# Attention maxima: masked tiles signalled singly, one transpose, and a lead of one and a half head groups instead of two

## The chip, the cores and the metric

The kernel runs on one core of one Trainium2 chip. The metric is the device time of one execution in microseconds (us); the kernel before takes 3792.62 us, the median of three runs.

## The reference

One block of a vision transformer on 16 images: pixel unshuffle and a two-layer token network, causal attention with 16 heads of width 16 over 1024 tokens, and a quantized feed-forward network. The change touches attention alone:

```python
q, k, v = (proj(q_heads), proj(k_heads), proj(v_heads))     # heads of width 16
scores = jnp.einsum('bhqd,bhkd->bhqk', q, k) * scale
causal = jnp.triu(jnp.ones((S, S), bool), k=1)
scores = jnp.where(causal, -jnp.inf, scores)
attn = jax.nn.softmax(scores, axis=-1)
out = jnp.einsum('bhqk,bhkd->bhqd', attn, v)
```

The softmax needs the largest allowed score of each query before the exponentials.

## The kernel before, in words

`phase_attention` (the second of the kernel's stages) works through 64 steps: 16 images times 4 head groups of 4 heads. The steps of an image are unrolled, the images are a hardware loop. Every score is computed twice.

**The maxima** (called A here). With queries on the partitions, TensorE computes 38 tiles of at most 128 x 512 scores for a head group (`a_pair`, L864); VectorE reduces each to its maxima (`maxima`, L795). Tiles come in pairs, e = 0 and 1: e = 0 uses rows 0 to 47 of the array, e = 1 rows 64 to 111, so the two of a pair lie in different halves of the array's rows. A tile on the diagonal gets the causal mask by two small matmuls of a mask pattern (L894), which stand in the same half with 64 rows. Per step there are 8 full pairs and 11 masked ones: 8 with one block (256 to 512 columns wide, here 384 or 512), 2 of 2x256 and 1 of 4x128. Tiles go round three PSUM banks (`ps_a`, `t % NA`); each matmul of a new tile waits on `a_read` until VectorE has read the tile that was in its bank (`before`, L581). VectorE waits on `a_ready`, a counter.

**The way of the maxima into the scores.** POOL negates the maxima and splits each into three bf16 parts (`cut_max`, L690, five operations). TensorE transposes them in eight matmuls (`turn`, L899), ACT copies the 12 x 1024 result to `mrow` (`turn_out`, L732), and SP sends it by two DMAs into spare rows of the queries (`max_rows`, L611). So the score matmul of the next step subtracts the maximum by itself.

**The scores proper** (B). Keys are on the partitions, in 12 units per step (`scores`, L941): unit u takes one block of 128 keys; units 0 to 3 belong to the first 512 queries (512, 384, 256 and 128 columns), 4 to 11 to the second (512 five times, then 384, 256, 128). ACT takes the exponential (L748) from the two banks of `ps_s`, POOL masks the diagonal blocks (units 0 to 3 and 8 to 11, L713), and the value product (`values`, L925) for a unit comes two units later (`LAG`). ACT copies the finished output of 512 queries (L757), SP stores it.

**The order on TensorE** is written out by hand. In each unit come: one or two score matmul groups, in units with two groups the first A pair of the unit, in unit `TURN_AFTER` the transposes, then the values of two units before, and then the unit's other A pairs. Which pairs belong to which unit says `A_SLOTS` (f full, w one masked block, b several):

```python
for kinds in ("fw", "f", "f", "b", "fw", "fw", "fw", "fw", "fw", "ww", "b", "b")
```

The A tiles in the units of step n are those of step n + 2; so the tiles of steps 0 and 1 are computed ahead of the loop, and the last two steps have none. In these, VectorE quantizes the weights of the next stage and TensorE turns them (`turn_weights`).

Of the kernel before, what the change touches and what calls it, by code (L numbers as in the profile page):

```python
# [449 lines left out]
def phase_attention(nc, S):  # L450
# [42 lines left out]
    with ExitStack() as ctx:  # L493
# [91 lines left out]
        def by_half(tile):  # L585

            return tile[:].rearrange("p q (e j) -> p q e j", e=2)
# [10 lines left out]
        def _(sp):  # L598
# [12 lines left out]
            def max_rows(k, at):  # L611

                sp.wait_ge(s_read, at + 3)
                for e in range(2):
                    row = HALF * e + SR
                    sp.dma_start(qst[k][row:row + PARTS].bitcast(F32).rearrange("a j n -> a (j n)"),
                                 mrow[2 * PARTS * e:2 * PARTS * e + 2 * PARTS, :]).then_inc(rows_in[k], 16)
# [5 lines left out]
            def body(b, last):  # L623
                for k in range(G):
# [39 lines left out]
        def _(pool):  # L664
# [25 lines left out]
            def cut_max(n, k):  # L690
# [7 lines left out]
                nc.gpsimd.tensor_copy(mpart[:, :, :, 0, :], by_half(nmax)).then_inc(neg, 1)  # L698
                pool.wait_ge(neg, 4 * n + 2)
                nc.gpsimd.tensor_tensor(by_half(mrest), by_half(nmax), mpart[:, :, :, 0, :],  # L700
                                        ALU.subtract).then_inc(neg, 1)
                wait_alone(pool, passed, neg, 4 * n + 3)
                nc.gpsimd.tensor_copy(mpart[:, :, :, 1, :], by_half(mrest)).then_inc(neg, 1)
                pool.wait_ge(neg, 4 * n + 4)
                nc.gpsimd.tensor_tensor(mpart[:, :, :, 2, :], by_half(mrest), mpart[:, :, :, 1, :], ALU.subtract)\
# [25 lines left out]
        def _(act):  # L731
            def turn_out(at, bank, before):  # L732
# [4 lines left out]
                nc.scalar.copy(mrow[:], ps_s[0:PARTS * HG, bank, 0, :].bitcast(BF16)).then_inc(s_read, 1)  # L737
# [125 lines left out]
        def _(pe):  # L863
            def a_pair(n, k, t):  # L864
# [12 lines left out]
                last = [None, None]  # L877
                for x, (q, i, at, kc, w) in enumerate(parts):
                    for e in range(2):
                        if x == 0 and not (isinstance(n, int) and n == 0 and t + e < NA):  # L880
                            pe.wait_ge(a_read, len(A_TILES) * n + before(t + e) + 1)
                        rows = slice(HALF * e, HALF * e + SR)
                        last[e] = nc.tensor.matmul(banks[e][:, at:at + w],  # L883
                                                   qst[k][rows, i, P * q:P * q + P],
                                                   kst[k][rows, i, CH * kc:CH * kc + w], start=x == 0, stop=kind == "full",
                                                   skip_group_check=True)
                if kind != "full":
                    copies = CH // wide if j is None else 1
                    for half in range(2):
                        for e in range(2):  # L890
                            rows = slice(HALF * e, HALF * e + HALF)
                            at = wide - P + HALF * half
                            out = banks[e][:, 0:copies * wide].rearrange("p (s n) -> p s n", s=copies)[:, :, at:at + HALF]
                            last[e] = nc.tensor.matmul(out, pick[rows, half, :], mask[rows, half, 0:copies, :],  # L894
                                                       start=False, stop=True, skip_group_check=True)
                for e in range(2):
                    last[e].then_inc(a_ready, 1)

            def turn(at, bank, n):  # L899
# [3 lines left out]
                rows = ps_s[0:PARTS * HG, bank, 0, :].bitcast(BF16)  # L903
# [860 lines left out]
```

## Time and profile before

| | |
|---|---|
| median of 3 runs (lowest, highest) | 3792.62 us (3789.71, 3795.55) |
| the profiled execution: time, span | 3796.67 us, 3794.9 us |
| attention stage, first tile read to last value product | 1077.9 to 2966.4 us |
| busy over the span: TensorE, VectorE, ACT, POOL | 92%, 76%, 54%, 35% |
| the reduction of A tiles on VectorE (L811) | 2432 x 657 ns |
| exponentials on ACT (L748) | 1280 x 936 ns |
| TensorE: A products (L883), masks (L894) | 3072 x 417 ns, 2816 x 210 ns |
| TensorE: scores (L920), values (L936), transposes (L905) | 3072 x 389 ns, 6144 x 508 ns, 8 a step |

PE is TensorE's matmul, PEld its weight load, DVE is VectorE. Matmuls overlap, so that counts times means are more than the busy time. In an order of time a line gives start and length in us, the engine, the program line and operation, output and input, the count of instructions merged into it, and in brackets how long the engine was idle before and what ended that.

### The profile page before, as it was taken

What the parts mean: (1) busy time and instruction counts of PE and PEld (TensorE: products, weight loads), DVE (VectorE), ACT (ScalarE), POOL (GpSimd) and SP (SyncE); (2) the same over time, 40 slices, a digit from 0 to 9 for tenths busy, and PEclk for the clock granted to TensorE, in tenths of its full rate; (3) what the DMA queues carried; (4) which work ended last, traced back from release to release, by engine and by line L of the source; (5) the groups of instructions that cost most, each with busy time, mean ns of one, the idle gap of its engine ahead of it and who ended that gap; (6) DMA issues with size and microseconds to landing.
All of it is one profiled execution on the core that took longest, in us unless ns stands there. A gap on an engine that the chain in (4) does not pass through costs nothing. (4 is left out here: it accounts for less than half of the span.)

```text
span 3794.9 us, 84239 instructions
## 1 busy us (share of the span) xinstructions
PE 3489.9 (92%) x25896; PEld 2137.5 (56%) x25896; DVE 2902.8 (76%) x5346; ACT 2063.4 (54%) x2694; POOL 1310.3 (35%) x1753
## 2 busy tenths in 40 slices
PE   8999999999859999999999999999999898687998
PEld 7888888888734444444444444444443687233443
DVE  6666666666557787888888888788787598797998
ACT  2333333333206676676666676666666322786776
POOL 3444444444302212212212212222222244564776
PEclk9999999999959999999999999999999999898999
DMA  2333333333364454454454454455452686000333
GB/s 102 133 133 133 133 133 133 133 133 133 122 128 99 96 104 86 93 107 86 94 100 92 90 100 96 88 100 98 89 98 55 205 287 227 0 0 11 111 111 122
DMA packets 186542, 416.54 MB, mean 110 GB/s; under 512 B 22792, under 2 KB 41096, under 8 KB 185864
## 3 DMA queue, kind: packets, MB, share of 16 engines
q1 hardware_dynamic: 186352, 413.59, 42.8%
q8 instruction: 169, 2.77, 0.3%
q14 instruction: 21, 0.17, 0.0%
HBM read 223.81 MB, written 184.55 MB: 108 GB/s over the span
## 5 line engine op out<-in xcount | busy, mean ns | idle before, releaser
L811 DVE TENSOR_REDUCE p_mx<-p_ps_a 128x1 f32<-128x512 f32 (+3 forms) x2432 | 1468.0, 657 | 380.9 <-PE p_ps_a L894 209.5
L748 ACT ACTIVATE p_prob<-p_ps_s 128x1024 f32<-128x1024 f32 (+2 forms) x1280 | 1145.2, 936 | 581.4 <-PE p_ps_s L920 581.3
L883 PE MATMUL p_ps_a<-p_k,p_q 48*128 48x512 f32 (+3 forms) x3072 | 810.0, 417 | 74.5 <-DMA p_v<-scratch_v 28.5
L713 POOL TENSOR_SCALAR_AFFINE_SELECT p_prob<-p_prob 128x512 f32<-128x512 f32 x512 | 325.1, 635 | 1432.5 <-ACT p_prob L748 1429.3
L883 PEld LDWEIGHTS p_ps_a<-p_k,p_q 48*128 48x128 f32 x3072 | 376.7, 189 | 744.3 <-DVE p_mx L811 642.6
L936 PE MATMUL p_ps_o<-p_prob,p_v 128*32 128x512 f32 (+3 forms) x6144 | 673.7, 508 | 34.3 <-ACT p_osb L757 33.7
L920 PE MATMUL p_ps_s<-p_q,p_k 64*128 64x512 f32 (+3 forms) x3072 | 505.2, 389 | 21.8 <-ACT p_mrow L737 13.9
L920 PEld LDWEIGHTS p_ps_s<-p_q,p_k 64*128 64x128 f32 x3072 | 265.8, 190 | 81.6 <-ACT p_mrow L737 33.8
L1383 PE MATMUL p_ps_gu<-yt,wgt 128*128 (+3 forms) x768 | 235.0, 388 | 70.9 <-DVE p_z L1492 33.4
L365 PE MATMUL p_ps_y<-p_w2h,p_gh 128*128 128x256 f32 x1024 | 289.4, 283 | 0.4 <-DVE p_gl L290 0.4
L366 PE MATMUL p_ps_y<-p_w2l,p_gh 128*128 128x256 f32 x1024 | 286.6, 280 | 0.0
L367 PE MATMUL p_ps_y<-p_w2h,p_gl 128*128 128x256 f32 x1024 | 286.6, 280 | 0.0
L190 ACT ACTIVATE p_g<-p_ps_h,p_b 128x512 f32<-128x512 f32 x256 | 176.3, 689 | 192.7 <-PE p_ps_h L367 186.5
L1383 PE MATMUL p_ps_gu<-yt,wut 128*128 (+3 forms) x768 | 231.2, 383 | 0.0
L894 PE MATMUL p_ps_a<-p_mask,p_pick 64*128 64x64 bf16 (+2 forms) x2816 | 220.5, 210 | 0.0
L936 PEld LDWEIGHTS p_ps_o<-p_prob,p_v 128*32 128x32 f32 x6144 | 126.1, 109 | 167.5 <-issue 122.1
L365 PE MATMUL p_ps_h<-p_xh,p_w1h 128*128 128x512 f32 x512 | 202.3, 395 | 11.2 <-DVE p_xl L282 11.2
L366 PE MATMUL p_ps_h<-p_xl,p_w1h 128*128 128x512 f32 x512 | 202.6, 396 | 0.0
L367 PE MATMUL p_ps_h<-p_xh,p_w1l 128*128 128x512 f32 x512 | 201.1, 393 | 0.0
L367 PEld LDWEIGHTS p_ps_y<-p_w2h,p_gl 128*128 128x128 f32 x1024 | 195.0, 190 | 0.0
L366 PEld LDWEIGHTS p_ps_y<-p_w2l,p_gh 128*128 128x128 f32 x1024 | 193.8, 189 | 1.3
L365 PEld LDWEIGHTS p_ps_y<-p_w2h,p_gh 128*128 128x128 f32 x1024 | 193.0, 189 | 2.0 <-DVE p_gl L290 0.6
(174 smaller groups left out, 5480.8 us busy)
## 6 DMA issues: line engine op xcount, KB each, us to landing
scratch_qkr<-p_qk SPq DMA_DIRECT2D x128, 512.0 KB, 2.8
p_q<-scratch_qkr SPq DMA_DIRECT2D x384, 128.0 KB, 4.3
p_k<-scratch_qkr SPq DMA_DIRECT2D x384, 128.0 KB, 5.4
scratch_h<-p_h SPq DMA_DIRECT2D x64, 512.0 KB, 3.5
scratch_v<-p_vsb SPq DMA_DIRECT2D x32, 1024.0 KB, 5.6
p_v<-scratch_v SPq DMA_DIRECT2D x64, 512.0 KB, 6.7
scratch_o<-p_osb SPq DMA_DIRECT2D x128, 256.0 KB, 5.7
p_o<-scratch_o SPq DMA_DIRECT2D x32, 1024.0 KB, 7.1
```

The costliest lines, as they stand in the source:

```text
L190: nc.scalar.activation(g[:, k, :], ps_h[:, k % 2, :], ACT.Gelu, bias=b1[:, k:k + 1]).then_inc(gelu_done, 1)
L365: nc.tensor.matmul(out, lh, rh, start=start, stop=False, **kw)
L366: nc.tensor.matmul(out, lh, rl, start=False, stop=False, **kw)
L367: return nc.tensor.matmul(out, ll, rh, start=False, stop=stop, **kw)
L713: nc.gpsimd.affine_select(out=part, in_=part, compare_op=ALU.is_ge, fill=0.0, base=0, pattern=[[0, HG], [1, P]], channel_multiplier=-1).th ...
L748: nc.scalar.activation(prob[u % NP][:, heads[0]:heads[-1] + 1, c0:] .rearrange("p (j e) n -> p e j n", e=2), ps_s[:, pair_bank(k, at), :, ...
L811: nc.vector.tensor_reduce(dst, src, AX_X, ALU.max).then_inc(a_read, 1)
L883: last[e] = nc.tensor.matmul(banks[e][:, at:at + w], qst[k][rows, i, P * q:P * q + P], kst[k][rows, i, CH * kc:CH * kc + w], start=x == 0, ...
L894: last[e] = nc.tensor.matmul(out, pick[rows, half, :], mask[rows, half, 0:copies, :], start=False, stop=True, skip_group_check=True)
L920: last = nc.tensor.matmul(ps_s[:, pair_bank(k, pair_at(u, tail) + half), e, at:at + CH - c0], kst[k][rows, j, P * kb:P * kb + P], qst[k][r ...
L936: last = nc.tensor.matmul(ps_o[32 * hh:32 * hh + VW, c0:], vst[k][:, kb // 4, kb % 4, hh, :], prob[u % NP][:, hh, c0:], start=first, stop= ...
L1383: last = nc.tensor.matmul(ps_gu[0:m, pair, j, :], w[:, k, t * P:t * P + m], xq[:, n, k, :], start=k == 0, stop=k == KT - 1)
```

## The change

Four things change. (1) `a_pair` issues a tile with its masks as a whole, e = 0 first, then e = 1; before, products and masks of the two alternate. Each tile's last matmul raises `a_ready`, before and after. (2) The split maxima lie in `mpart` as 96 columns, and `turn` is one transpose of 128 x 96 instead of eight of 128 x 12; `mrow` becomes 96 x 128, and each of the two DMAs reads 48 rows of 512 bytes. (3) The tiles of a head group start in unit 6 of the step two before and go on in units 0 to 5 of the step before (`A_START`, `A_ORDER`): the lead is one and a half steps. Ahead of the loop stand the 38 tiles of step 0 and 20 of step 1. (4) For this, `cut_max` moves on POOL from between the masks of units 0 and 1 to before that of unit 8, the turn from unit 5 to unit 7, and on SP the rows for the maxima go behind the store of the first output.

```diff
-    A_TILES = [(*slot, e) for slots in A_SLOTS for slot in slots for e in range(2)]
-    A_FIRST = [2 * sum(len(slots) for slots in A_SLOTS[:u]) for u in range(UNITS)]
-    TURN_AFTER = 5
+    A_START = 6
+    A_ORDER = [(A_START + i) % UNITS for i in range(UNITS)]
+    A_TILES = [(*slot, e) for u in A_ORDER for slot in A_SLOTS[u] for e in range(2)]
+    A_FIRST = [2 * sum(len(A_SLOTS[v]) for v in A_ORDER[:A_ORDER.index(u)]) for u in range(UNITS)]
+    TURN_AFTER = 7
...
-        mpart = sb("mpart", [P, 8, 2, PARTS, 2], BF16)
+        mpart = sb("mpart", [P, 2, PARTS, 2, 8], BF16)
...
-        mrow = sb("mrow", [PARTS * HG, 2 * CH])
+        mrow = sb("mrow", [PARTS * HG * 8, P])
...
+                    store(b, k, 0)
                     if not (last and k == 3):
                         max_rows((k + 1) % G, pair(4 * b + k, TURN_AT))
-                    store(b, k, 0)
...
-                        if u == 1 and not (last and k == 3):
+                        if u == UNITS - 4 and not (last and k == 3):
                             cut_max(n + 1, (k + 1) % 4)
...
-                nc.scalar.copy(mrow[:], ps_s[0:PARTS * HG, bank, 0, :].bitcast(BF16)).then_inc(s_read, 1)
+                nc.scalar.copy(mrow[:], ps_s[0:PARTS * HG * 8, bank, 0, :].bitcast(BF16)[:, 0:P]).then_inc(s_read, 1)
...
-                last = [None, None]
-                for x, (q, i, at, kc, w) in enumerate(parts):
-                    for e in range(2):
-                        if x == 0 and not (isinstance(n, int) and n == 0 and t + e < NA):
-                            pe.wait_ge(a_read, len(A_TILES) * n + before(t + e) + 1)
-                        rows = slice(HALF * e, HALF * e + SR)
-                        last[e] = nc.tensor.matmul(banks[e][:, at:at + w],
...
+                for e in range(2):
+                    if not (isinstance(n, int) and n == 0 and t + e < NA):
+                        pe.wait_ge(a_read, len(A_TILES) * n + before(t + e) + 1)
+                    rows = slice(HALF * e, HALF * e + SR)
+                    for x, (q, i, at, kc, w) in enumerate(parts):
+                        last = nc.tensor.matmul(banks[e][:, at:at + w], qst[k][rows, i, P * q:P * q + P],
...
+                    if kind != "full":
+                        rows = slice(HALF * e, HALF * e + HALF)
+                        for half in range(2):
...
+                            last = nc.tensor.matmul(out, pick[rows, half, :], mask[rows, half, 0:copies, :],
+                                                    start=False, stop=True, skip_group_check=True)
+                    last.then_inc(a_ready, 1)
...
-                for qb in range(8):
-                    last = nc.tensor.transpose(rows[:, P * qb:P * qb + P],
-                                               mpart[:, qb].rearrange("p e a j -> p (e a j)"), ident[:])
-                last.then_inc(s_ready, 1)
+                nc.tensor.transpose(ps_s[0:PARTS * HG * 8, bank, 0, :].bitcast(BF16)[:, 0:P],
+                                    mpart[:].rearrange("p e a j q -> p (e a j q)"), ident[:]).then_inc(s_ready, 1)
...
-                a_b, a_k = (b, k + 2) if k < 2 else (b + 1, k - 2)
-                ahead = not (last and k >= 2)
+                ahead = 2 if u >= A_START else 1
+                a_b, a_k = (b, k + ahead) if k + ahead < G else (b + 1, k + ahead - G)
...
-                for t in range(0, len(A_TILES), 2):
+                for t in range(0, A_FIRST[0] if k else len(A_TILES), 2):
```

On TensorE, unit 7 before (scores, a full pair, the values of unit 5, a masked pair of 512 columns):

```order
L914 REGISTER_ALU
L920 MATMUL p_ps_s<-p_q,p_k 128x512 x2
L881 REGISTER_ALU
L883 MATMUL p_ps_a<-p_k,p_q 128x512
L881 REGISTER_ALU
L883 MATMUL p_ps_a<-p_k,p_q 128x512
L936 MATMUL p_ps_o<-p_prob,p_v 32x512 x4
L881 REGISTER_ALU
L883 MATMUL p_ps_a<-p_k,p_q 128x512
L881 REGISTER_ALU
L883 MATMUL p_ps_a<-p_k,p_q 128x512
L894 MATMUL p_ps_a<-p_mask,p_pick 128x64 x4
```

The same unit in the change (from the full pair on):

```order
L885 MATMUL p_ps_a<-p_k,p_q 128x512
L882 REGISTER_ALU
L885 MATMUL p_ps_a<-p_k,p_q 128x512
L900 REGISTER_ALU
L901 MATMUL p_ps_s<-p_ident,p_mpart 96x128
L931 MATMUL p_ps_o<-p_prob,p_v 32x512 x4
L882 REGISTER_ALU
L885 MATMUL p_ps_a<-p_k,p_q 128x512
L893 MATMUL p_ps_a<-p_mask,p_pick 128x64 x2
L882 REGISTER_ALU
L885 MATMUL p_ps_a<-p_k,p_q 128x512
L893 MATMUL p_ps_a<-p_mask,p_pick 128x64 x2
```

The transpose (L901) now stands between the full pair and the values, once; the masks of the first tile stand ahead of the second tile's product. On POOL, the operations on the maxima (`nmax`, `mrest`, `mpart`) in the change, between the masks of the probabilities for units 3 and 8:

```order
L715 AFFINE_SELECT p_prob<-p_prob 128x4x128
L53 REGISTER_ALU
L695 TENSOR_SCALAR p_nmax<-p_mx 128x32
L53 ISA
L700 CAST p_mpart<-p_nmax 128x2x16
L701 REGISTER_ALU
L702 TENSOR_TENSOR p_mrest<-p_nmax,p_mpart 128x4x8
L53 REGISTER_ALU
L705 CAST p_mpart<-p_mrest 128x2x16
L706 REGISTER_ALU
L707 TENSOR_TENSOR p_mpart<-p_mrest,p_mpart 128x2x16
L53 REGISTER_ALU
```

Before, this block stood between the masks of units 0 and 1; its operations are the same, with other strides.

## Rows read from the trace of the kernel before

**Rows 1.** Steady stretch: length; busy PE, PEld, DVE, ACT, POOL; granted clock; DMA share, GB/s.
```profile
2000.00:2100.00 100.00, 93.37 (x858) 43.63 (x858) 80.50 (x137) 67.54 (x82) 23.46 (x50) 1.00 0.48 91
```

**Rows 2.** The ACT cast of the maxima in the loop: durations in ns, first and last start.
```profile
L737 ACT CAST p_mrow<-p_ps_s x62: 984/985/1001, 1153.2 to 2899.6; 12x1024 f32<-12x1024 bf16 x62
```

**Rows 3.** Order of time in unit 7 of one step.
```profile
2018.53 0.78 PE L920 MATMUL p_ps_s<-p_q,p_k 64*128 64x512 f32 x4
...
2019.34 0.18 PEld L883 LDWEIGHTS p_ps_a<-p_k,p_q 48*128 48x128 f32 x1 [0.23 <-DVE p_mx L811]
2019.77 1.07 PE L936 MATMUL p_ps_o<-p_prob,p_v 128*32 128x512 f32 x8
...
2020.76 0.49 PE L883 MATMUL p_ps_a<-p_k,p_q 48*128 48x512 f32 x2
2021.10 0.23 PE L894 MATMUL p_ps_a<-p_mask,p_pick 64*128 64x64 bf16 x4
...
2021.37 0.69 DVE L811 TENSOR_REDUCE p_mx<-p_ps_a 128x1 f32<-128x512 f32 x1 [0.43 <-PE p_ps_a L894]
```

**Rows 4.** Order of time: a masked pair of unit 4, and one ahead of the loop.
```profile
2012.80 0.23 PE L894 MATMUL p_ps_a<-p_mask,p_pick 64*128 64x64 bf16 x2
2012.87 0.48 PE L920 MATMUL p_ps_s<-p_q,p_k 64*128 64x512 f32 x1
2013.00 0.23 PE L894 MATMUL p_ps_a<-p_mask,p_pick 64*128 64x64 bf16 x2
...
1099.29 0.86 PE L894 MATMUL p_ps_a<-p_mask,p_pick 64*128 64x64 bf16 x3
1100.20 1.29 DVE L811 TENSOR_REDUCE p_mx<-p_ps_a 128x1 f32<-128x512 f32 x2 [0.37 <-PE p_ps_a L894]
```

**Rows 5.** Order of time: the turn in unit 5.
```profile
2013.06 0.71 PE L920 MATMUL p_ps_s<-p_q,p_k 64*128 64x512 f32 x3
...
2014.73 0.56 PE L905 MATMUL p_ps_s<-p_ident,p_mpart 128*12 128x128 bf16 x7 [0.38 <-ACT p_prob L748]
2015.07 0.31 PE L936 MATMUL p_ps_o<-p_prob,p_v 128*32 128x128 f32 x3
...
2015.47 0.98 ACT L737 CAST p_mrow<-p_ps_s 12x1024 f32<-12x1024 bf16 x1
...
2016.04 1.02 DVE L811 TENSOR_REDUCE p_mx<-p_ps_a 128x1 f32<-128x384 f32 x2 [0.58 <-PE p_ps_a L894]
```

**Rows 6.** Order of time: the first full pair of unit 0.
```profile
2002.85 1.10 PE L883 MATMUL p_ps_a<-p_k,p_q 48*128 48x512 f32 x2 [0.26 <-DVE p_mx L811]
2003.44 0.18 PEld L883 LDWEIGHTS p_ps_a<-p_k,p_q 48*128 48x128 f32 x1 [0.41 <-DVE p_mx L811]
```

**Rows 7.** Order of time: the first values behind each copied output, units 2 and 6.
```profile
2007.45 1.07 PE L936 MATMUL p_ps_o<-p_prob,p_v 128*32 128x512 f32 x8 [0.56 <-ACT p_osb L757]
...
2017.18 0.16 PEld L936 LDWEIGHTS p_ps_o<-p_prob,p_v 128*32 128x32 f32 x8 [0.29 <-ACT p_osb L757]
```

**Rows 8.** Before the loop: VectorE by stretch (busy, clock, DMA), by line; turn; scores.
```profile
1105.10:1117.20 12.10, 10.28 (x18) 0.50 0.88 135
1117.20:1132.40 15.20, 12.48 (x21) 0.50 0.00 0
...
L811 DVE TENSOR_REDUCE p_mx<-p_ps_a 128x1 f32<-128x512 f32 (+3 forms) x38 | 22.8, 656 | 24.9 <-PE p_ps_a L883 20.6 <-PE p_ps_a L894 4.3
...
1130.99 1.02 PE L905 MATMUL p_ps_s<-p_ident,p_mpart 128*12 128x128 bf16 x8
1132.05 1.00 ACT L737 CAST p_mrow<-p_ps_s 12x1024 f32<-12x1024 bf16 x1 [67.21 <-PE p_ps_s L905]
...
1136.57 1.22 PE L920 MATMUL p_ps_s<-p_q,p_k 64*128 64x512 f32 x4 [4.56 <-DMA p_q<-p_mrow]
```

**Rows 9.** Order of time: the last cast of the maxima.
```profile
2926.53 1.00 ACT L737 CAST p_mrow<-p_ps_s 12x1024 f32<-12x1024 bf16 x1
```

**Rows 10.** By line: the longest of POOL's five operations on the maxima (count, busy, mean ns, idle).
```profile
L700 POOL TENSOR_TENSOR p_mrest<-p_nmax,p_mpart 128x32 f32<-128x32 f32 x54 | 13.6, 253 | 4.6
```

More of the change, by code:

```diff
@@ L585, in by_half @@
         def by_half(tile):
-            return tile[:].rearrange("p q (e j) -> p q e j", e=2)
+            return tile[:].rearrange("p q (e j) -> p e j q", e=2)
         def a_width(qb):
@@ L697, in cut_max @@
                 wait_alone(pool, passed, neg, 4 * n + 1)
-                nc.gpsimd.tensor_copy(mpart[:, :, :, 0, :], by_half(nmax)).then_inc(neg, 1)
+                nc.gpsimd.tensor_copy(mpart[:, :, 0], by_half(nmax)).then_inc(neg, 1)
                 pool.wait_ge(neg, 4 * n + 2)
-                nc.gpsimd.tensor_tensor(by_half(mrest), by_half(nmax), mpart[:, :, :, 0, :],
+                nc.gpsimd.tensor_tensor(by_half(mrest), by_half(nmax), mpart[:, :, 0],
                                         ALU.subtract).then_inc(neg, 1)
                 wait_alone(pool, passed, neg, 4 * n + 3)
-                nc.gpsimd.tensor_copy(mpart[:, :, :, 1, :], by_half(mrest)).then_inc(neg, 1)
+                nc.gpsimd.tensor_copy(mpart[:, :, 1], by_half(mrest)).then_inc(neg, 1)
                 pool.wait_ge(neg, 4 * n + 4)
-                nc.gpsimd.tensor_tensor(mpart[:, :, :, 2, :], by_half(mrest), mpart[:, :, :, 1, :], ALU.subtract)\
+                nc.gpsimd.tensor_tensor(mpart[:, :, 2], by_half(mrest), mpart[:, :, 1], ALU.subtract)\
                     .then_inc(cut, 1)
@@ L876, in a_pair @@
                     parts = [(q, i, P * (q // 2 + i), q // 4, P) for q in (0, 4) for i in range(2)]
-                last = [None, None]
-                for x, (q, i, at, kc, w) in enumerate(parts):
-                    for e in range(2):
-                        if x == 0 and not (isinstance(n, int) and n == 0 and t + e < NA):
-                            pe.wait_ge(a_read, len(A_TILES) * n + before(t + e) + 1)
-                        rows = slice(HALF * e, HALF * e + SR)
-                        last[e] = nc.tensor.matmul(banks[e][:, at:at + w],
-                                                   qst[k][rows, i, P * q:P * q + P],
-                                                   kst[k][rows, i, CH * kc:CH * kc + w], start=x == 0, stop=kind == "full",
-                                                   skip_group_check=True)
@@ L887, in a_pair @@
[L887 to L891, printed above, removed]
+                copies = CH // wide if j is None else 1
+                for e in range(2):
[4 more added lines that the diff above has]
+                        last = nc.tensor.matmul(banks[e][:, at:at + w], qst[k][rows, i, P * q:P * q + P],
+                                                kst[k][rows, i, CH * kc:CH * kc + w], start=x == 0,
+                                                stop=kind == "full", skip_group_check=True)
+                    if kind != "full":
+                        rows = slice(HALF * e, HALF * e + HALF)
+                        for half in range(2):
@@ L892, in a_pair @@
                             at = wide - P + HALF * half
                             out = banks[e][:, 0:copies * wide].rearrange("p (s n) -> p s n", s=copies)[:, :, at:at + HALF]
[L894 to L897, printed above, removed]
+                            last = nc.tensor.matmul(out, pick[rows, half, :], mask[rows, half, 0:copies, :],
+                                                    start=False, stop=True, skip_group_check=True)
@@ L952, in scores @@
                     pe.wait_ge(rows_in[k], 16 * 2 * (b + 1))
-                    if ahead:
-                        pe.wait_ge(loaded[a_k], 16 * LOADS * (a_b + 1))
-                tiles = range(A_FIRST[u], A_FIRST[u] + 2 * len(A_SLOTS[u]), 2) if ahead else ()
+                tiles = range(A_FIRST[u], A_FIRST[u] + 2 * len(A_SLOTS[u]), 2)
+                if last and k + ahead >= G:
+                    tiles = ()
+                elif u == A_START:
+                    pe.wait_ge(loaded[a_k], 16 * LOADS * (a_b + 1))
                 score_pair(n, k, u, 0, tail)
@@ L959, in scores @@
                     for t in tiles[:1]:
-                        a_pair(n + 2, a_k, t)
+                        a_pair(n + ahead, a_k, t)
                     tiles = tiles[1:]
@@ L966, in scores @@
                 for t in tiles:
-                    a_pair(n + 2, a_k, t)
+                    a_pair(n + ahead, a_k, t)
             def turn_weights(i):
```

3 lines of the change are left out of this document (1 added, 2 removed).

## The prediction

> **What bounds the kernel now.** I read the busy time by stage first, then single steps of the attention stage in order of time, then its start and end. TensorE is busy 93.4 us of 100 there, VectorE 80.5, POOL 23.5, at a full granted clock [rows 1]. Yet neither engine is the bound alone. The ACT cast of the maxima, once a step, starts 62 times between 1153.2 and 2899.6 us [rows 2], so a step lasts 28.6 us on average.
>
> The order in time shows a ring. VectorE reads a tile of 512 columns in 0.69 us, three banks hold tiles, so a tile's matmul waits until the tile three before is read. In unit 7 the second full tile is loaded at 2019.34, when VectorE has just read a bank; the value product follows 0.43 later (2019.77), the masked pair 0.99 after that (2020.76), its masks 0.34 later (2021.10), and VectorE, idle for 0.43, goes on at 2021.37 [rows 3]. Then the next bank comes free and it starts again. Whoever shifts one link shifts the step.
>
> **Part 1: masked tiles one by one.** Before, both tiles' products stand first, then the four masks, alternating between the array's row halves; now all of the first tile (product, two masks, signal) stands ahead of the second. Instructions are neither added nor removed (11 masked pairs a step). Two facts decide the price. First, do the two halves still work at once? In unit 4 a score product runs at 2012.87, between the first tile's masks (2012.80) and the second's (2013.00), though all four masks stand ahead of it in the program [rows 4]. So a matmul waiting for its own half doesn't stop a later one in the other half, and the second tile's product can start beside the first's as before: price 0. The other end is the rival below.
>
> The Trainium skill (TensorE: Matmul & The Clock Gate, Part 3, The mechanism) says that matmuls start and end in strict program order, with no reordering. By that rule the time would be that of the first rival, about 3885 us; the starts in unit 4 disagree with it.
>
> Second, what is gained? At the start of the stage the first tile's masks begin at 1099.29, but VectorE, idle for 0.37, reads that tile only at 1100.20, 0.91 later; in unit 7 it is 0.27 [rows 3, 4]. The first tile's signal is held until the second tile's masks, which stood ahead of its last one in the program, are done. The new order takes the hold away wherever the second tile had to wait for its bank. In the steady step that is rare (unit 4 is such a place) and VectorE is busy there: I take under 0.1 us a step. At the start it is every pair: VectorE's idle time put down to masks is 4.3 us in the first head group, and in the stretch with the last 20 tiles of the second it is busy 12.48 of 15.20, so idle 2.7 [rows 8].
>
> **Part 2: one transpose.** Eight transposes take 0.34 us from the first to the value product (14.73 to 15.07 within 2000 us) and the ACT cast of 12x1024 takes 0.98 [rows 5]. One transpose of 96 columns: between 0.06 (an eighth, with the next start) and 0.30 (if the array must change its layout twice around it; a value product follows a tile's load by 0.43 with the tile's 512 columns in that time, [rows 3]). The 96x128 copy I put between 0.12, an eighth, and 0.98, and take 0.3, a fixed part on top of the eighth. It lies behind ACT's exponentials of unit 7, while its bank is next needed by unit 8's second score; if that cover went it would cost those 0.3. The two DMAs now move 48 pieces of 512 B instead of 6 of 4 KB; before, scores went on 3.5 us after their issue (the cast ends at 1133.05, scores 1136.57, [rows 8]). In the loop they have the 9 us from unit 7 to the next unit 0, so even twice the time is hidden.
>
> **Part 3: a step and a half ahead, in the steady step.** I walk the shifts against the old step.
> *Wrap leaves unit 0.* The 38 tiles on 3 banks leave two over, so the first two tiles of a head group use the banks of the last two. Before, unit 0's second tile was loaded at 2003.44, 0.59 behind the first (2002.85), both held by VectorE [rows 6]. The wrap moves away: -0.59, of which I keep 0.40 (an estimate, bounds 0 and 0.59), since unit 2's values wait for the ACT copy of the output anyway, 0.56 idle at 2007.45 [rows 7], and ACT's exponentials ahead of it follow the scores only partly.
> *Turn leaves unit 5.* The values there would start 0.43 behind the second tile instead of behind exponential and turn. VectorE's idle 0.58 at 2016.04 [rows 5] goes, and some 0.08 of held signal: VectorE is at -0.40 - 0.66 = -1.06.
> *Wrap arrives in unit 6.* Its second tile now needs the last tile of unit 5 to be read: 2016.04 - 1.06 + 1.02 (two reads, [rows 5]) + 0.05 for the signal (an estimate) = 2016.05, values 0.43 later, 2016.48, against 2017.18 before [rows 7]: -0.70. So of 1.06 a third is given back.
> *Turn arrives in unit 7.* Scores start at 2018.53 - 0.70 = 2017.83 [rows 3]. The turn needs the bank of these very scores, so it waits for their exponential; in unit 5 that took 2013.06 to 2014.73, 1.67 [rows 5]. So the turn is at 2019.50 and the values at 2019.56 to 2019.80, against 2019.77 before: -0.21 to +0.03. The turn wipes out almost all that was gained. With the 0.07 of part 1, I take -0.05 us a step; with the bounds of the first shift, -0.3 to +0.3. Over 61 steps: **-3 us (-18 to +18)**.
> What the moves touch on other queues: POOL's five operations on the maxima, at most 0.25 us each [rows 10], under 2 us with the waits between them, now stand ahead of unit 8's mask, in the pause between its masks of units 0 to 3 and 8 to 11. They start when unit 5's last tile is read (about 2016.2) and end by 2018.2, 1.3 ahead of the turn. Only if the new strides made them twice as slow would the turn wait for them, some 0.7. SP stores the first output ahead of the rows for the maxima; that output is copied before the turn, so SP holds nothing up. The wait for a loaded head group comes half a step later: only more slack.
>
> **Part 4: start and end.** Before, two whole groups (76 tiles) are read before the first score; now 58. The 18 that leave took 12.1 us at half the granted clock (0.50, the 1.2 GHz level) [rows 8]: -12.0. The held signals, 4.3 + 2.7 = 7.0, go by four fifths: -5.5 (bounds 0 and 7.0). Eight transposes at this clock take 1.02 and the cast 1.00 [rows 8]; both shrink: -1.5. Sum **-19** (-12 to -21), provided the rows' DMA finds its queue empty: the DMA engines were 0.88 busy with loads in the stretch up to 1117.2 and idle after it [rows 8], and the new first score would be at 1117.6. Those 18 tiles now run in the last but two half steps, which had none: the casts on either side lie 2926.53 - 2899.6 = 26.9 apart [rows 2, 9] against 28.6 for a step with all tiles: **+1.7** (0 to +4, half a step's tiles with another clock). The weights for the next stage are then cut half a step later; TensorE turns them only a step on.
>
> **Sum.** -19 + 1.7 - 3 = -20.3. The profiled execution took 3796.67 us (span 3794.9), 4 above the median of the runs, 3792.62; from the median it gives **3772 us**. With start, end and step at their bounds the sum runs from -39 to +10; down to 3754 it is the forecast's own range, and what lies above 3785 I count as rival (b).
>
> **Rivals.**
> (a) *The halves no longer work at once* (slower). If TensorE starts matmuls in program order, the second tile's product waits for the first's masks: at least the 0.34 from load to mask, plus 0.04. In units 0 and 4 to 8 the next unit's second full tile waits for a bank about as long, which hides it; on the path are unit 3, the second pair of 9, 10 and 11, and half in 9's first: some 1.7 us a step, 104 over the stage, less a start of -14 and with the end's 1.7: about 3885. It outweighs the start as soon as 0.3 us a step is lost. Against it stands unit 4 [rows 4]; for it, that there only two masks had to wait, while units 3, 10 and 11 would leave three to five. If just those three units lose their overlap it is 1.2 a step: 3850. Chance 0.13.
> (b) *The turn in unit 7 costs more than it did in 5*: a later exponential, a double change of layout, or maxima that come late. Each 0.1 us is 6 us; at +0.3 the start's gain is gone: 3790, no change, up to 3805. For it: values of 512 columns wait behind this turn, those in unit 5 had 128. Chance 0.17, with 0.04 of it over the upper limit of no change.
> (c) *The step gains*: the turn hides between the second tile and the values, because exponential 7 starts earlier, or all 0.59 of the wrap is kept. -0.5 a step, 3745. Against it: ACT starts that exponential only when the scores are there. Chance 0.13.
> (d) *The start isn't shorter*: the first scores still wait for the loads in flight. Then -12 becomes -8 or so: 3783. Chance 0.05.
>
> **How the numbers follow.** The forecast has 0.52. A measurement of this kernel tells 0.2%, 7.6 us, from no change: faster is below 3785. Forecast, (c) and (d): 0.70 faster; (b) 0.13 the same; (a) and the rest of (b) 0.17 slower. The range leaves out (a) and the lower part of (c): 3750 to 3798.
>
> **What would show it.** First score near 1117 us and VectorE's idle behind masks nearly gone before it; masks of both tiles still starting within some 0.02 us of each other in units 5 to 8, with first-half and second-half products side by side; turns within 0.3 us of 28.6 apart on average; VectorE's idle near 0 in unit 5, about 0.6 at unit 6 and 1.1 behind the turn of unit 7; no wait of scores on the cast. I am wrong if products of one pair run one behind the other, or if the step changes by more than 0.3.

## The result and the profile after

The changed kernel takes **3751.73 us** (median of 4 runs, 3749.20 to 3755.15) against 3791.16 for the kernel before (4 runs, 3789.45 to 3795.55): ratio 0.9879, 95% interval [0.9864, 0.9895], so 39.4 us less. The forecast was 20 us less: the right sign, inside the range, but half the size. The profiled execution took 3749.20 us (span 3747.5), 2.5 below its median; the one before lay 5.5 above its median, so the two traces differ by 47.4.

The steady stretch of the changed kernel, and the one in which VectorE reads its first 47 tiles (windows; columns as in [rows 1]):

```profile
2000.00:2100.00 100.00, 95.84 (x835) 46.35 (x835) 79.52 (x139) 67.16 (x83) 22.04 (x47) 1.00 0.58 104
1078.00:1105.00 27.00, 26.15 (x109) 15.37 (x107) 26.23 (x47) 0.00 (x0) 1.20 (x5) 0.50 0.99 149
```

TensorE is busy 95.8 us of 100 instead of 93.4 [rows 1]. At the start VectorE reads tile after tile, 26.23 of 27 us, where it had waited 4.3 us behind masks in the first head group alone [rows 8]. Then come turn, cast and first score (order of time, the changed kernel):

```profile
1109.95 0.34 PE L901 MATMUL p_ps_s<-p_ident,p_mpart 128*96 128x128 bf16 x1
1110.33 0.26 ACT L739 CAST p_mrow<-p_ps_s 96x128 f32<-96x128 bf16 x1 [46.79 <-PE p_ps_s L901]
1115.84 0.80 PE L915 MATMUL p_ps_s<-p_q,p_k 64*128 64x512 f32 x2 [5.54 <-DMA p_q<-p_mrow]
```

Turn and cast take 0.34 and 0.26 for 1.02 and 1.00 [rows 8]. The rows' DMA is slower, 5.3 us from the cast's end to the scores instead of 3.5. The first score comes at 1115.84 instead of 1136.57.

One step from unit 6 to unit 7, in order of time, TensorE and then VectorE:

```profile
2009.56 0.91 PE L885 MATMUL p_ps_a<-p_k,p_q 48*128 48x512 f32 x2
2010.40 1.06 PE L931 MATMUL p_ps_o<-p_prob,p_v 128*32 128x512 f32 x8
2011.40 0.45 PE L885 MATMUL p_ps_a<-p_k,p_q 48*128 48x384 f32 x2
2011.68 0.24 PE L893 MATMUL p_ps_a<-p_mask,p_pick 64*128 64x64 bf16 x4
2011.75 0.72 PE L915 MATMUL p_ps_s<-p_q,p_k 64*128 64x512 f32 x4
2012.29 0.77 PE L885 MATMUL p_ps_a<-p_k,p_q 48*128 48x512 f32 x2
2013.35 0.26 PE L901 MATMUL p_ps_s<-p_ident,p_mpart 128*96 128x128 bf16 x1 [0.29 <-ACT p_prob L750]
2013.54 1.07 PE L931 MATMUL p_ps_o<-p_prob,p_v 128*32 128x512 f32 x8
...
2004.35 5.58 DVE L813 TENSOR_REDUCE p_mx<-p_ps_a 128x4 f32<-128x512 f32 x10 [0.50 <-PE p_ps_a L893]
2011.95 2.22 DVE L813 TENSOR_REDUCE p_mx<-p_ps_a 128x1 f32<-128x384 f32 x4 [0.61 <-PE p_ps_a L893]
2015.14 1.89 DVE L813 TENSOR_REDUCE p_mx<-p_ps_a 128x1 f32<-128x512 f32 x3 [0.97 <-PE p_ps_a L893]
```

The picture is the one that was forecast: in units 4 and 5 VectorE reads ten tiles without a pause; it waits 0.61 in unit 6 (forecast 0.6) and 0.97 behind the turn of unit 7 (forecast 1.1). All four masks of a pair start within a few hundredths of each other (x4 in 0.24), so the halves still work at once. The turn is the one place where TensorE waits here.

**Where the 47.4 us lie.** A step is counted from the first score matmul of a unit 0 to the next. First score 20.7 earlier; steps 0 to 4 another 1.6; steps 5 to 59 take 1551.3 us instead of 1571.7, 20.4 less; the last steps 1.7 more, as forecast; the stages behind attention 6.4 less. Of the 20.4, 10.9 is the undisturbed step (median 28.146 instead of 28.345, times 55), and 9.6 comes from steps longer than the median: their surplus falls from 12.8 to 3.2 us. Three things in this list are not in the forecast, and the experiments go for them.

### The profile page after: what moved, and what is told of

Read it like the earlier page. It is cut to its first block and busy times, and to the rows that moved or that the text cites. A ratio compares the mean times of both kernels' runs of the same rounds, so it can differ in the third digit from the quotient of the medians.

```text
span 3747.5 us, 83315 instructions
## 1 busy us (share of the span) xinstructions
PE 3491.6 (93%) x25448; PEld 2175.3 (58%) x25448; DVE 2874.5 (77%) x5346; ACT 2020.2 (54%) x2694; POOL 1323.0 (35%) x1753
## 5 line engine op out<-in xcount | busy, mean ns | idle before, releaser
L813 DVE TENSOR_REDUCE p_mx<-p_ps_a 128x1 f32<-128x512 f32 (+3 forms) x2432 | 1441.1, 656 | 380.3 <-PE p_ps_a L893 223.1
L885 PE MATMUL p_ps_a<-p_k,p_q 48*128 48x512 f32 (+3 forms) x3072 | 855.9, 415 | 37.3 <-DMA p_v<-scratch_v 27.9
L885 PEld LDWEIGHTS p_ps_a<-p_k,p_q 48*128 48x128 f32 x3072 | 419.8, 187 | 671.1 <-DVE p_mx L813 548.0
L931 PE MATMUL p_ps_o<-p_prob,p_v 128*32 128x512 f32 (+3 forms) x6144 | 661.9, 503 | 46.1 <-ACT p_osb L759 43.6
L915 PE MATMUL p_ps_s<-p_q,p_k 64*128 64x512 f32 (+3 forms) x3072 | 542.2, 390 | 8.6 <-DMA p_q<-p_mrow 5.5
L915 PEld LDWEIGHTS p_ps_s<-p_q,p_k 64*128 64x128 f32 x3072 | 303.2, 188 | 59.8 <-ACT p_prob L750 38.8
L893 PE MATMUL p_ps_a<-p_mask,p_pick 64*128 64x64 bf16 (+2 forms) x2816 | 264.7, 210 | 0.0
```

The source lines that it names most:

```text
L813: nc.vector.tensor_reduce(dst, src, AX_X, ALU.max).then_inc(a_read, 1)
L885: last = nc.tensor.matmul(banks[e][:, at:at + w], qst[k][rows, i, P * q:P * q + P], kst[k][rows, i, CH * kc:CH * kc + w], start=x == 0, st ...
L893: last = nc.tensor.matmul(out, pick[rows, half, :], mask[rows, half, 0:copies, :], start=False, stop=True, skip_group_check=True)
L915: last = nc.tensor.matmul(ps_s[:, pair_bank(k, pair_at(u, tail) + half), e, at:at + CH - c0], kst[k][rows, j, P * kb:P * kb + P], qst[k][r ...
L931: last = nc.tensor.matmul(ps_o[32 * hh:32 * hh + VW, c0:], vst[k][:, kb // 4, kb % 4, hh, :], prob[u % NP][:, hh, c0:], start=first, stop= ...
```

## What the forecast had no term for, in the trace of before

*A pause of VectorE at each image.* Before, the steps that begin an image last 28.7 us. At the first two tiles of the step that begins the fourth image, and of the step after it (order of time, kernel before; PEld is the load of the second tile):

```profile
1487.51 0.18 PEld L883 LDWEIGHTS p_ps_a<-p_k,p_q 48*128 48x128 f32 x1 [0.41 <-DVE p_mx L811]
1488.13 1.29 DVE L811 TENSOR_REDUCE p_mx<-p_ps_a 128x1 f32<-128x512 f32 x2 [0.47 <-PE p_ps_a L883]
...
1517.73 0.18 PEld L883 LDWEIGHTS p_ps_a<-p_k,p_q 48*128 48x128 f32 x1 [0.41 <-DVE p_mx L811]
1517.81 1.29 DVE L811 TENSOR_REDUCE p_mx<-p_ps_a 128x1 f32<-128x512 f32 x2
```

VectorE starts to read 0.62 after that load instead of 0.08. It has just closed a head group, and with it a pass of its loop over the images: its reads stand 0.55 us further apart there than in other steps, and the step loses 0.37 by it.

*Falls of TensorE's clock.* In the same step the value products of unit 2 take 1.93 us instead of 1.07 (windows ahead of, in and behind them; the granted clock is the third number from the end):

```profile
1486.00:1490.00 4.00, 3.61 (x30) 1.70 (x25) 3.33 (x7) 2.17 (x3) 1.40 (x5) 1.00 0.00 0
1491.80:1494.30 2.50, 2.41 (x10) 0.71 (x12) 0.00 (x0) 0.89 (x1) 0.92 (x2) 0.51 0.28 105
1494.30:1514.00 19.70, 18.86 (x170) 8.61 (x166) 16.63 (x28) 13.68 (x16) 1.90 (x3) 0.98 0.69 124
```

Through these 2.5 us the clock stands at the lower level (0.51, 1.2 GHz). Such a fall costs 0.9 to 1.6 us of its step; seven begin in steps 5 to 59 before, two in the changed kernel.

*A stall outside attention.* In the stage behind it TensorE stops amid eight transposes, for nothing that the profile shows (order of time, kernel before):

```profile
3192.28 0.82 PE L1269 MATMUL p_ps_t<-p_ident,p_on 128*128 128x128 f32 x6
3196.88 0.38 PE L1269 MATMUL p_ps_t<-p_ident,p_on 128*128 128x128 f32 x2 [3.79 <-issue]
```

In the changed kernel this stall isn't there.

## The experiments

Ratios are to the kernel before, run beside each (its medians were 3797 to 3800 in these comparisons, 3791 beside the change). "Step" is the median of steps 5 to 59; "surplus" what these 55 take beyond it, in the 13 that begin an image, and in the others; "start" the moment step 2 begins (the first two steps lie among the loads and vary); "rest" what follows the start of the last value product.

| kernel | ratio | start | step | surplus | rest |
|---|---|---|---|---|---|
| before | 1 | 1199.9 | 28.345 | 10.3, 2.5 | 828.8 |
| part 1 | 0.9981 [0.9967, 0.9996] | 1194.0 | 28.362 | 10.1, 2.6 | 830.8 |
| part 2 | 0.9969 [0.9953, 0.9984] | 1197.4 | 28.028 | 25.8, 4.4 | 823.8 |
| part 3 (and 4) | 1.0189 [1.0163, 1.0216] | 1184.1 | 28.487 | 71.8, 18.9 | 833.7 |
| VectorE's jump moved | 0.9968 [0.9958, 0.9979] | 1200.4 | 28.337 | 1.0, 4.8 | 831.9 |
| change, loop's end shifted | 1.0078 [1.0049, 1.0107] | 1187.1 | 28.142 | 71.8, 7.4 | 826.2 |
| part 3, shifted | 1.0020 [1.0007, 1.0032] | 1201.8 | 28.484 | 7.2, 17.8 | 824.8 |
| part 2, shifted | 0.9976 [0.9962, 0.9991] | 1203.0 | 28.024 | 13.4, 4.9 | 826.0 |
| change without part 1 | 0.9991 [0.9977, 1.0005] | 1188.6 | 28.262 | 10.7, 19.8 | 825.0 |
| the change | 0.9879 [0.9864, 0.9895] | 1179.5 | 28.146 | 0.1, 3.1 | 822.4 |

### One part alone

Part 1 alone is the new loop over e of `a_pair`, part 2 the new layouts of `mpart` and `mrow` with the one transpose, part 3 (which brings part 4) these lines and what goes with them on SP and POOL:

```diff
+    A_START = 6
+    TURN_AFTER = 7
...
-                a_b, a_k = (b, k + 2) if k < 2 else (b + 1, k - 2)
+                ahead = 2 if u >= A_START else 1
```

> The kernel before with part 1 alone: a masked tile stands with its two masks and its signal ahead of the other tile. Theory S (the forecast's ledger, step for step: part 1 takes 5.5 us from the start and next to nothing from the steps): the first score comes 5 to 7 us earlier, the undisturbed step stays at 28.3 us, time about 3786. Theory P1 (the 0.20 us that the changed kernel gains in each undisturbed step come from the signals no longer held): the undisturbed step falls to about 28.15 and the time to about 3774. Theory J (steps that begin an image are 0.37 us longer because VectorE's jump back to the head of its loop lies at the first tile of unit 0): this run keeps them, since the jump isn't moved.

> The kernel before with part 2 alone: one transpose of 96 columns and a copy of 96x128, still in unit 5, still two steps ahead. Theory S: the start is 1.5 us shorter, the values of unit 5 come 0.1 to 0.3 us earlier, and VectorE's wait behind them swallows part of it; time 3785 to 3790. Theory P2 (the step's gain of 0.20 us comes from the short turn alone): undisturbed step 28.15, time about 3778. Theory W (it comes from the new places of wrap and turn): the step stays within 0.1 us of 28.34.

> The kernel before with part 3 alone: the maxima run a step and a half ahead, the wrap lies in unit 6, the turn in unit 7, with eight transposes and the old order of masks. Theory W (the new places alone give the step's gain): undisturbed step 28.15, the 0.37 us at each image gone, time about 3760. Theory W2 (the places gain, but only with the short turn, since the turn in unit 7 holds the values there): the step is 0.15 to 0.3 us longer than 28.15, so 28.3 to 28.45, time 3766 to 3778. Both: start 12 to 13 us shorter, no extra at the start of an image (theory J), and, if falls of TensorE's clock follow from the idle time in units 0 to 2, few of them.

Part 1: theory S holds. The start is 5.9 shorter, the step unchanged, the extra at each image stays. The first score alone came earlier than expected (1126.17 for 1136.57, 10.4 instead of 5 to 7), but nearly half of that is gone when step 2 begins. Part 2: theory P2 holds for the step, which falls by 0.32 us, more than the whole change gains. Yet the time falls little, since the surplus more than doubles. Part 3: W fails. W2 comes near in the number (28.487, for 28.3 to 28.45) but not in its reason: behind the short turn, too, the new places make the step longer (28.028 with part 2 alone, 28.262 with parts 2 and 3). The time was missed by 100 us: alone, the new places make the kernel 1.9% *slower*. Most of that stands in the steps that begin an image, 2 to 9 us longer each. There (order of time):

```profile
1244.78 0.43 PE L938 MATMUL p_ps_o<-p_prob,p_v 128*32 128x128 f32 x8
1247.28 0.51 PE L922 MATMUL p_ps_s<-p_q,p_k 64*128 64x256 f32 x4 [2.07 <-issue]
```

And by windows, ahead of this place and behind it (columns as above):

```profile
1241.00:1245.00 4.00, 3.93 (x40) 2.14 (x38) 3.73 (x7) 2.84 (x4) 1.04 (x2) 1.00 0.01 4
1255.00:1269.00 14.00, 13.73 (x88) 7.30 (x88) 8.61 (x17) 8.32 (x10) 1.14 (x5) 0.60 0.68 113
```

TensorE stands still for 2.07 us between units 1 and 2, released by nothing ("issue"): here its program jumps back to the head of the image loop. Then the clock is at 0.60 for much of a step. So stalls of 1.3 to 2.8 us cost 2 to 9 here.

### VectorE's jump moved

```diff
+            maxima(2, 0, True, 0, 6)
             with fori(dve, 0, BATCH - 1) as b:
-                for k in range(G):
+                maxima(4 * b + 2, 0, True, 6)
+                for k in range(1, G):
                     maxima(4 * b + k + 2, k, True)
...
+                maxima(4 * b + 6, 0, True, 0, 6)
```

> The kernel before, all of its order on TensorE kept; only VectorE's loop over the images is cut elsewhere, so that its jump back lies behind the sixth tile of a head group, where VectorE has 1.8 us to wait anyway, instead of between two head groups. Theory J: the 14 or so steps that begin an image lose their extra 0.37 us, 5 us in all; time about 3786. If the falls of TensorE's clock in the steps that begin an image (the 12th, 28th and 44th) are set off by the jump's idle time too, another 4 to 6 us: about 3781. Theory N (the extra has another cause, a jump of TensorE or the changes of registers): no step changes, 3791.

Theory J holds: the steps that begin an image are like all others (28.33), and 9 of their 10.3 us of surplus are gone; the time falls by 8 to 16 us. Five of the nine are the jump. The rest are falls of the clock, and these have in part only moved: one instead of four begins in a step that begins an image, five instead of three in the others. In the changed kernel the head group ends in unit 5 and the jump lies in front of unit 6's first tile, which VectorE has to wait for anyway. So its cost of 0.37 us a time, 5 us in all, left with part 3 unforeseen.

### The place of TensorE's loop in memory

Why does the jump of TensorE stall part 3 alone and neither the kernel before nor the change? Instructions reach the core by their own DMA queue, in packets of 16 KB (the page's part 3: packets, MB; before, then the change):

```profile
q8 instruction: 169, 2.77, 0.3%
```
```profile
q8 instruction: 155, 2.54, 0.3%
```

In the loop TensorE runs some 250 instructions from the start of one packet to that of the next (244 to 258 on average, by kernel), so a packet holds about 256. Counted so in the compiled program, the image loop closes at packet 15.34 in the kernel before and with part 1, at 15.07 with part 2, at 15.02 with part 3, at 14.75 in the change. The traces show the distances between these places (70, 82 and 152 instructions ahead of that of before), not where a packet begins. A pass fetches ten packets in the first four and nine in the last: 14 passes, 14 packets fewer. And the kernels that stall are those whose jump stands, by this count, just behind a packet's beginning. Waits that are long fulfilled, put ahead of the loop, move only its place:

```diff
+            for _ in range(140):
+                pe.wait_ge(masks, 1)
             pe.wait_ge(rows_one, 1)
             turn(0, 0, 0)
```

> The changed kernel with 140 waits on a semaphore that has long been raised put ahead of the image loop on TensorE (70 instructions). They do no work; they only move the loop's code, so that its closing jump lies 5 instructions behind a boundary of 16 KB of TensorE's program, where it lay in the run with part 3 alone, instead of 191 behind one. Theory K (code position: instructions come in blocks of 16 KB, and a jump that stands close behind a block's start finds TensorE without instructions): TensorE stands 1.4 to 2.9 us without a releaser behind unit 1 of each image's first step, its clock falls in several of these steps, as in the run with part 3 alone; 14 images times 2 to 7 us, so 30 to 95 us more than the change, 3780 to 3850. Theory M (the eight transposes in unit 7 or the old order of masks caused those stalls): none here, time as the change, 3752.

> Part 3 alone again (eight transposes, old order of masks), with 164 such idle waits ahead of the loop (82 instructions), so that its closing jump lies 87 instructions behind a block's start, as in the kernel before. Theory K: the stalls of 1.4 to 2.9 us and most falls of the clock go; what is left is a start 16 us shorter, no extra 0.37 us at each image (5 us), and a step 0.15 us longer (9 us): about 12 us less than the kernel before measured beside it, ratio 0.995 to 0.998. Theory M: time as without the waits, ratio 1.019.

> Part 2 alone again (one transpose in unit 5, two steps ahead), with 140 idle waits, its loop closing where that of the kernel before does. Theory K: the stalls of 0.7 to 3.4 us behind unit 1 and the long falls of the clock go, and the undisturbed step of 28.03 us shows in the time: 0.32 times 61 is 19 us, with the start 2 us: ratio 0.993 to 0.996 to the kernel before. Theory M (the stalls belong to the one transpose): ratio 0.997 as without the waits.

Theory K holds. The change with its loop's end at 15.02 takes 3829.8 us: no instruction of a step differs, the undisturbed step is the same (28.142), and the image steps carry 71.8 us of surplus. Order of time in one of them:

```profile
1958.35 0.43 PE L931 MATMUL p_ps_o<-p_prob,p_v 128*32 128x128 f32 x8
1961.12 0.79 PE L915 MATMUL p_ps_s<-p_q,p_k 64*128 64x256 f32 x4 [2.33 <-issue]
1961.84 1.93 PE L931 MATMUL p_ps_o<-p_prob,p_v 128*32 128x512 f32 x8
```

The times of the instruction packets show what TensorE waits for. In the three kernels that stall (part 2, part 3, the shifted change) a packet starts between 1.7 us ahead of the jump and 1.0 us behind it in each of the 42 passes, and TensorE's next matmul starts 2.6 to 3.1 us behind that packet's start, so the later the packet, the longer the stall (0.4 to 3.3 us). In the 154 passes of the other eleven kernels none starts in the 2.1 us ahead of the jump or the 0.9 us behind it. For the stall of part 3 shown above, which ends at 1247.28 (DMA queue in the window 1244.6 to 1244.7):

```profile
q8 instruction: 1, 0.02, 58.2%
```

In turn part 3 with its end at 15.34 loses nine tenths of its image surplus (71.8 to 7.2), from 1.0189 to 1.0020. That is still more than expected: the 164 waits cost the start some 12 us (first score 1132.8 instead of 1120.5), and 17.8 us of falls of the clock stayed. Part 2 with its end at 15.34 has no such stall left, but loses only half of its surplus at images (25.8 to 13.4); its ratio, expected at 0.993 to 0.996, hardly moves, with a start 6 us longer and falls of the clock left, three of them of 2 to 6 us.

The same holds for the stall in the stage behind attention: it stands in the four kernels whose TensorE program is as long as before (7359 instructions: before, parts 1 and 3, the jump moved: 3 to 4 us each, rest 829 to 834) and in none with 7247 (all with part 2 and no added waits: rest 822 to 827). The 112 instructions are the 56 transposes, a load and a matmul each, that part 2 takes out of the program. Here too TensorE goes on 2.3 to 2.6 us behind the start of a packet (in the kernel before 3194.31, then 3196.88), and this code follows a loop that ended 3.7 us ahead of the stall. The Trainium skill (Runtime: NRT & Kernel Launch, Instruction fetch mechanics) says that instructions are fetched in 16 KiB blocks, ahead and in sequence, and that a taken branch whose target isn't in the two blocks at hand has to wait for its target's block. The packets and the stalls agree; that such a jump is free at 15.34 and 14.75, and that code without a jump can stall for 3.79 us, goes beyond the page.

### Without part 1, and the wait in unit 2

> The changed kernel without part 1: tiles of a pair alternate as before, all else as changed; its loop's code lies where that of the change does, 191 instructions behind a block's start. The start gets 5 to 6 us longer (held signals). If part 1 is worth nothing in the step, the undisturbed step stays at 28.15 and no stalls show: 3757, ratio to the kernel before 0.990. If part 1's order costs or gains in the step, the step says how much: 0.1 us is 6 us.

The expected 3757 was 38 us too low: the time is that of the kernel before. The step is 0.11 longer, at the places of held signals (unit 5 by 0.05, unit 6 by 0.07), and the clock falls in 20 of the 55 steps, in long stretches in every second one, at 1.5 us each (order of time of one):

```profile
2025.96 0.50 PE L919 MATMUL p_ps_s<-p_q,p_k 64*128 64x256 f32 x4
2027.04 1.83 PE L935 MATMUL p_ps_o<-p_prob,p_v 128*32 128x512 f32 x8 [0.59 <-ACT p_osb L759]
```

The windows ahead of it and around it:

```profile
2021.80:2026.40 4.60, 4.52 (x46) 2.47 (x42) 4.32 (x9) 3.42 (x5) 1.06 (x2) 1.00 0.00 0
2027.00:2029.40 2.40, 2.36 (x11) 0.67 (x13) 0.00 (x0) 0.84 (x1) 0.86 (x2) 0.54 0.42 118
```

Each fall in this kernel begins where TensorE has waited for ACT's copy of the output. In all kernels with the new places the falls in steps that begin no image start in unit 2 or unit 6, the two units with this wait. It can't be the cause of every fall: in the kernel before, in part 1, and where VectorE's jump or part 2's loop is moved, they start in unit 1, ahead of that wait (in one step of before at 2205.2, where the values of unit 2 start at 2206.60). So the wait was filled, without and with part 1, and the turn's wait in unit 7 was taken away too:

```diff
                 if UNIT_PAIRS[u] == 2:
                     score_pair(n, k, u, 1, tail)
+                if UNIT_PAIRS[u] == 2 or u == 2:
                     for t in tiles[:1]:
...
+                if old:
+                    values(*old)
                 if u == TURN_AFTER and not tail:
                     turn(pair(n, TURN_AT), pair_bank(k, TURN_AT), n + 1)
-                if old:
-                    values(*old)
```

> The changed kernel without part 1, whose clock fell in about every second step, each time at the values of unit 2 (1.83 us instead of 1.06), right behind TensorE's 0.59 us of waiting for ACT's copy of the output. One edit: in unit 2 the pair for the maxima is issued ahead of those values, into this wait. Theory F (the fall is set off by that wait): the falls go, which is some 25 us, and the step gets 0.2 to 0.5 us shorter beside, 12 to 30 us: ratio 0.977 to 0.990 to the kernel before. Theory H (the falls come from the held signals or from the step's whole idle time, wherever it lies): the step gets shorter but the falls stay: ratio 0.990 to 0.996.

> The changed kernel with the same one edit in unit 2. Its wait there is 0.65 us. If the pair fits into it and VectorE, idle there, reads its tiles the sooner: step 0.2 to 0.5 us shorter than 28.15, no falls of the clock: 3720 to 3740 where the change alone has 3752 (ratio to the kernel before 0.980 to 0.986). If the pair only delays the values of unit 2 and everything behind them by its own length (0.3 us of it): 3752 to 3765.

> The changed kernel with the turn in unit 7 behind the values instead of ahead of them, so that the values need not wait for the exponential of unit 7. Theory T (the forecast's: the turn holds the values of unit 7): they start 0.4 to 0.5 us earlier, 0.43 behind the second tile's load; the step gets 0.2 to 0.5 us shorter, time 3720 to 3740. Theory R (ring: what comes behind, the exponentials or the second score of unit 8, which needs the turn's bank copied, takes the gain back): step within 0.1 us, 3746 to 3758.

> The changed kernel with both edits: the pair of unit 2 ahead of the values, and the turn behind the values in unit 7. If they lie at independent places, the gains add: step 27.2 to 27.8, time 3695 to 3730. If one ring through VectorE and the exponentials binds the step, the second edit adds nothing to the first.

| kernel | us | ratio | step | surplus |
|---|---|---|---|---|
| without part 1, filled | 3765.85 | 0.9909 [0.9887, 0.9930] | 28.020 | 4.0, 14.5 |
| change, filled | 3737.98 | 0.9835 [0.9813, 0.9857] | 27.900 | 0.1, -0.2 |
| change, turn behind values | 3741.26 | 0.9848 [0.9826, 0.9869] | 27.793 | 1.5, 8.7 |
| change, both | 3714.48 | 0.9773 [0.9751, 0.9795] | 27.547 | 0.2, -0.1 |

The fill shortens the step by 0.25 (by 0.24 without part 1) and the change's falls go. Without part 1 they leave unit 2, but 14 others begin in unit 6: theory F is right on the place, but the outcome is the one theory H gave, a shorter step (ratio 0.9909) with falls that stay. What decides whether a wait sets off a fall stays open. The turn behind the values gains 0.35 a step, all of it in unit 7 (3.19 to 2.83), as theory T said: that is what the turn's hold costs the change. Its time falls by less than the 21 us that this makes in 61 steps, since six falls came in. With both edits the gains add (0.60 against 0.25 + 0.35) and from step 5 on no fall is left before the last image: 3714.48 us, the fastest here, 37 us below the change (40 by the ratios). Unit 2 in it (order of time), and its steady stretch (windows):

```profile
2010.11 0.50 PE L915 MATMUL p_ps_s<-p_q,p_k 64*128 64x256 f32 x4
2010.44 0.44 PE L885 MATMUL p_ps_a<-p_k,p_q 48*128 48x512 f32 x2
2011.23 1.07 PE L931 MATMUL p_ps_o<-p_prob,p_v 128*32 128x512 f32 x8 [0.35 <-ACT p_osb L759]
```
```profile
2000.00:2100.00 100.00, 98.03 (x873) 47.63 (x871) 81.72 (x141) 67.52 (x83) 23.74 (x47) 1.00 0.48 90
```

## Why the prediction was right in sign and half in size

By the traces the change gained 47.4 us, the sum had 20.3. Of the 27 that are missing 17.4 lie in the steps, 6.4 behind attention, 3.3 at the start. So the step of the prediction that failed is the price of the steady steps: put at -3 us, with -18 as its lower bound, it measured -20.4 over 55 of the 61. In it one term was mis-sized, the end of the walk in unit 7 (-0.20 a step instead of -0.05), and two were put at nothing, VectorE's jump and TensorE's clock. Behind attention the place of the code was a third.

- **Part 4, start and end**: right. Forecast -19 and first score near 1117.6, measured -20.7 and 1115.84; end +1.7, measured +1.7. The shares hold less exactly: the held signals alone give 10.4 by the first score and 5.9 by the start of step 2 (forecast 5.5), and the change without part 1 has its first score 6.1 later; the one transpose gives 1.4 and 2.5 (1.5). Two traces with the same start, before and VectorE's jump moved, differ by 2.6.
- **Part 1, halves at once, price 0**: right; rival (a) fell with its rule of strict order: the masks of both tiles start together. The gain in the step, taken as 0.07, is 0.11 (28.262 to 28.146). What was missed is that without part 1 the change has 30 us of surplus instead of 3, by falls of the clock.
- **Part 3, the walk through a step**: the shape was right, the end failed. The forecast has VectorE at -1.06 behind unit 5 and -0.70 in unit 6; the scores of unit 6 come 1.28 earlier and those of unit 7 0.76 earlier (sums of the units' medians, 2.914 to 2.317 in unit 0, 2.98 to 2.11 in unit 5, 2.69 to 3.20 in unit 6). Then "the turn wipes out almost all that was gained": the values were put at -0.21 to +0.03, and the upper end was taken. Unit 7 grew by 0.55 (2.64 to 3.19), which leaves -0.2. The turn came 1.60 behind the scores instead of 1.67, and the values 0.19 behind the turn, the middle of 0.06 to 0.30. So -0.05 a step should have been -0.20: over 61 steps 9 us of what is missing.
- **Part 2 was costed as one term of that walk**, and the runs show it as the only part that shortens the step by itself (-0.32: 0.20 in unit 5, 0.13 in unit 6); the new places lengthen it (+0.14 alone, +0.23 behind part 2). Forecast (b) and (c) argued over the turn in unit 7; both describe something real, the turn's hold of 0.35 a step, but in the change it costs no more than forecast.
- **What the sum had no term for**: VectorE's jump (5 us, shown by moving it), TensorE's clock (the surplus at other causes, 12.8 - 5 = 8 down to 3, of which only the place is shown), and the code's place (the stall of 3.8 us among the 6.4 behind attention; what the other 2.6 are isn't shown). The last was luck and could as well have gone the other way: the same change with its loop 70 instructions further on is 0.8% slower than the kernel before.

## What to carry to other kernels

Before you price an edit of a looped kernel, look where each engine's loop jumps back and whether that engine is waited for there; and read an edit that changes the number of instructions with care, since moving the code alone made this kernel 2% slower, some 75 us. Test a gain or a loss at a second place of the code before you put it down to the edit. And when TensorE is nearly full, look at the few places where it waits. Taking away two such waits of 0.3 to 0.6 us gave as much as the whole change, nearly all of it as a shorter step (0.60 us). A wait can cost more than its length, since the clock may fall behind it (1.5 us a time here); why it does so only behind some stays open.

## What the runs showed of the hardware that was not expected

- A jump of TensorE costs nothing or 0.4 to 3.3 us, by where in a 16 KB packet of its program it stands (free at 0.34 and 0.75, dear at 0.02 and 0.07, by the count above): TensorE goes on 2.6 to 3.1 us behind the start of a packet of instructions. The clock behind it was granted at 0.60 on average with part 3 (1255 to 1269) and at 0.53 over 9 us in the shifted change, between its two levels. A jump of VectorE takes 0.55 us here.
- Waits that are fulfilled are not free: 140 to 164 of them ahead of the loop, 70 to 82 instructions at 0.11 us each, made the first score 4 to 12 us later.
- The halves of the array's rows do not always start together: in unit 3 of the change, where four products of the first tile stand ahead of the second tile, the second's first product starts 0.28 us behind the first's (2003.70 against 2003.41), while tiles of one product start 0.01 apart (unit 6). That TensorE looks only so far ahead would explain it, but isn't shown.
